# Loading images 11 to 29 of a streamed convolution whole instead of by halves

### What does this kernel compute?

```python
x: (32, 128, 96, 96) float32            # 32 images of 128 channels
v = group_norm(x, 32 groups)            # mean and variance of each image and group of 4 channels
f = relu(w1 @ v + b1)                   # 1x1 convolution, 128 -> 32 channels
pooled = max of v over a 3 x 3 grid of 32 x 32 blocks
g = relu(w1 @ pooled + b1)              # 9 taps for each of the 32 channels
W_dyn = wk * g + bk                     # a 3x3 kernel for each image
y = conv3x3(f, W_dyn, padding 1) + b_adap
out = x + w_fuse @ y + b_fuse           # 1x1 convolution, 32 -> 128 channels
```

### What does the change do?

The images 11 to 29 (halves 22 to 59) are each loaded by one transfer of 36864 bytes per partition. It is issued after the store of half h for odd h, where the second half's load stood before; the first half's load, which stood one store earlier, is gone. The one transfer waits until both halves' slots are stored, and counts on the semaphore of the first half's slot; whoever needs either half waits on that one. All other loads stay by halves or in two parts.

```diff
+WHOLE = range(11, 30)
...
+        def by_image(h):
+            return h // HALVES in WHOLE
+
+        def counted_on(h):
+            return h - h % HALVES if by_image(h) else h
+
         def loads(h):
-            return 16 * (h // SLOTS + (h % SLOTS >= HALVES))
+            s = counted_on(h)
+            return 16 * sum(1 for i in range(s % SLOTS, s + 1, SLOTS) if i >= HALVES and counted_on(i) == i)
...
                 if first < UPPER or not in_parts(h):
-                    eng.wait_ge(x_loaded[h % SLOTS], loads(h))
+                    eng.wait_ge(x_loaded[counted_on(h) % SLOTS], loads(h))
...
+            def load_image(m):
+                for k in range(HALVES):
+                    h = HALVES * m + k
+                    sp.wait_ge(x_stored[h % SLOTS], stored(h - SLOTS))
+                sp.dma_start(x_sb[:, m % NX, :], x_d[m]).then_inc(x_loaded[HALVES * m % SLOTS], 16)
...
                 elif DEEP < h < STEPS - SLOTS - 2:
-                    load(h - 2 + SLOTS)
+                    if not by_image(h - 2 + SLOTS):
+                        load(h - 2 + SLOTS)
+                    elif h % HALVES == 1:
+                        load_image((h - 2 + SLOTS) // HALVES)
```

### Where does the old version spend its time?

One profiled execution on the slowest core, in us unless ns is written; L12 is line 12 of the kernel. 1 busy time (PEld: TensorE's weight loads), 2 busy tenths in 40 slices (PEclk: granted clock), 3 DMA queues, 4 the chain that ended last, 5 costly groups with the idle time before them and its releaser, 6 DMA issues.

```text
span 726.7 us, 14467 instructions
## 1 busy us (share of the span) xinstructions
PE 644.5 (89%) x5794; PEld 265.5 (37%) x5794; DVE 684.9 (94%) x582; ACT 575.2 (79%) x702; POOL 573.7 (79%) x421
## 2 busy tenths in 40 slices
PE   1798999999999999999999998899998899999994
PEld 0333333343333334333333333333333333343341
DVE  6799999999999999999999999899899999899955
ACT  5877888888888888888888887788788788688730
POOL 6889888988888898888888977778877788788700
PEclk9999999999999999999999999999999999999998
DMA  9999999999999999999999999999999999999978
GB/s 355 422 422 429 429 425 429 430 422 434 426 431 430 428 431 428 431 429 428 430 431 429 429 425 432 431 430 428 428 430 430 431 427 430 414 417 350 408 311 305
DMA packets 25794, 303.51 MB, mean 418 GB/s; under 512 B 2624, under 2 KB 7552, under 8 KB 8448
## 3 DMA queue, kind: packets, MB, share of 16 engines
q1 hardware_dynamic: 25584, 302.46, 98.5%
q10 hardware_dynamic: 144, 0.13, 0.1%
HBM read 151.59 MB, written 150.99 MB: 416 GB/s over the span
## 4 chain that ended last, share of the span: by engine, by line
DVE 49%; DMA 31%; issue 6%; PE 5%; DVEq 0%; ACT 0%
DVE x_sb L499 28%; DVE strip_max L461 19%; DMA x_sb<-x_in 15%; DMA x_out<-x_sb 15%; PE c_ps L611 2%; PE ab_ps L588 1%; PE ab_ps L599 1%; DVE tapsel L487 1%; PE ab_ps L571 1%; DVE tapw L492 1%; DVE fbias L482 0%; DVE ref L472 0%; DVEq L70 0%; PE c_ps L618 0%; PE c_ps L627 0%
## 5 line engine op out<-in xcount | busy, mean ns | idle before, releaser
L499 DVE SCALAR_TENSOR_TENSOR x_sb<-c_ps,zbias,x_sb 128x1536 f32<-128x1536 f32 x190 | 342.1, 1800 | 10.7 <-PE c_ps L611 10.7
L461 DVE TENSOR_REDUCE strip_max<-x_sb 128x3 f32<-128x1536 f32 x192 | 332.4, 1735 | 0.2 <-DMA x_sb<-x_in 0.2
L306 POOL TENSOR_TENSOR sums<-sums,x_sb 128x1152 f32<-128x1152 f32 x120 | 317.2, 2643 | 13.2 <-POOL sums L306 0.4
L373 ACT ACTIVATE squares<-x_sb,ref 128x2304 bf16<-128x2304 f32 x128 | 282.6, 2208 | 45.5 <-DVE ref L472 26.6
L611 PE MATMUL c_ps<-fields,tapw 32*128 32x384 f32 x1520 | 182.7, 533 | 15.4 <-DVE x_sb L499 11.3
L306 POOL TENSOR_TENSOR sums<-x_sb 128x1152 f32<-128x1152 f32 x60 | 159.7, 2662 | 35.5 <-DMA x_sb<-x_in 35.5
L571 PE MATMUL ab_ps<-x_sb,w_fold 128*32 128x480 f32 (+2 forms) x1536 | 157.6, 536 | 4.1 <-ACT fields L409 1.2
L397 ACT ACTIVATE f_sb<-ab_ps,fbias 128x480 f32<-128x480 f32 (+1 forms) x192 | 119.6, 634 | 50.3 <-PE ab_ps L571 44.8
L588 PE MATMUL ab_ps<-f_sb,stw 128*32 128x392 f32 x1152 | 145.5, 514 | 1.3 <-ACT f_sb L397 1.3
L599 PE MATMUL ab_ps<-s_sb,const_sb 32*128 32x384 f32 x1152 | 137.6, 487 | 1.7 <-ACT s_sb L404 0.6
L611 PEld LDWEIGHTS c_ps<-fields,tapw 32*128 32x128 f32 x1520 | 65.5, 183 | 85.4 <-DVE x_sb L499 79.7
(11 more groups left out here) (52 smaller groups left out, 241.1 us busy)
## 6 DMA issues: line engine op xcount, KB each, us to landing
x_out<-x_sb SPq DMA_DIRECT2D x61, 2304.0 KB, 22.4
x_sb<-x_in SPq DMA_DIRECT2D x50, 2304.0 KB, 27.6
x_sb<-x_in SPq DMA_DIRECT2D x24, 1152.0 KB, 22.3
x_out<-x_sb SPq DMA_DIRECT2D x9, 768.0 KB, 5.5
x_sb<-x_in SPq DMA_DIRECT2D x6, 768.0 KB, 8.7
const_sb<-const_in SPq DMA_DIRECT2D x1, 352.5 KB, 10.6
const_sb<-const_in ACTq DMA_DIRECT2D x1, 128.0 KB, 5.3
w_sb<-w_in SPq DMA_DIRECT2D x1, 64.0 KB, 10.7
```

Of the source, the lines that this page charges most:

```text
L306: nc.gpsimd.tensor_tensor(to, quarter(h, 0) if j == 1 else to, quarter(h, j), ALU.add).then_inc(summed, 1)
L373: nc.scalar.activation(squares[:], half(h)[:, j * QPIX:(j + 1) * QPIX], ACT.Square, bias=ref[:, m % NX:m % NX + 1], scale=-1.0, accum_out= ...
L461: nc.vector.tensor_reduce(strip_max[:, p, :], blocks, AX.XY, ALU.max).then_inc(maxed, 1)
L499: nc.vector.scalar_tensor_tensor(part, c_banks(h, g)[:, :, 0:GPIX], zbias[:], part, ALU.add, ALU.add).then_inc(c_added, 1)
```

### How fast was the old version?

| what | before |
|---|---|
| time, median of 3 | 728.6 us |
| time of the profiled execution | 728.5 us |
| its span | 726.7 us |
| VectorE busy | 684.9 us (94%) |
| TensorE matmuls busy | 644.5 us (89%) |
| ScalarE, GpSimd busy | 575.2 us, 573.7 us (79% each) |
| read from HBM, written to it | 151.59 MB, 150.99 MB |
| share of 16 DMA engines taken by the large queue | 98.5% |
| bytes moved, mean over the span | 418 GB/s |
| chain that ended last | VectorE 49%, DMA 31%, issue 6%, TensorE 5% |

### Did it help?

Slower: a run takes 2.1% more time than it did.

The changed kernel took 744.31 us (median of 4 runs, 741.89 to 746.22) against 728.75 us for the kernel before on the same chip: a ratio of 1.0212, 95% interval 1.02 to 1.0224, 15.6 us more. The forecast was 739.3 us, range 735 to 745, so the time lies inside the range, 5 us above its middle value.

A forecast was written before the change was run, and what follows sets the result against it. The prediction took the DMA engines to set the pace mid-run and half 58's landing to fix the end. 728.6 + 11.0 for two more transfers = 739.6, less a little for longer rows: 739.3 us, range 735 to 745.

The forecast's parts named there:

- What bounds the kernel: DMA engines full at 429 GB/s from 400 to 620 us; the end hangs on half 58's landing by some 104 us.
- Two transfers, 11.0 us: Image 29 complete only after two more transfers of 2.36 MB: landing from 622.9 to about 633.9 us, 11.0 us later.
- The queue should stay full: Over the whole images, 22 us of transfers per two steps against VectorE's 21.2 us keeps stores early enough; no loss added.
- Longer rows give back 1 to 2 us: Loads of whole images with longer rows may run a little faster and give back 1 to 2 us.
- The rival, 8 to 10 us back by longer rows: Over 19 images, 36864-byte rows lift the rate 2%, ending near 729 us; chances: faster 0.03, within 0.2% 0.04.
- The forecast's lesser warning: If gaps open in the queue after all, each image adds some tenths of a us; hence the wide upper end.

The follow-up runs named there:

- the joint landing alone: Against the kernel before, all loads left in place; readers of a first half of images 11 to 29 also wait for the second half: 740.48 us, ratio 1.0162.
- the late place alone: Against the changed kernel, each whole image loaded as two half transfers back to back at the same place, each half waited for by itself: 735.07 us.
- whole images by short rows: Against the changed kernel, each whole image loaded by two transfers of 18432 bytes per partition back to back, still waited for as a whole: 744.35 us.

### Why was the prediction right in its direction and its main term, and 5 us short?

**Main cause.** The kernel became 15.6 us slower because the first half of an image counts as landed only together with the second, two transfers later in a queue that sets the pace. For the last whole image, 29, that landing went from 622.9 to 640.1 us, and all but 1.4 us of it reached the end. With the loads left in place and only the first half's readers made to wait for the second half, the kernel took 740.5 us against 728.6; with image 29 alone loaded whole it took 741.0 us. The forecast of 739.3 us had this; the measured 744.3 us hold a second term that it had put at nothing, 6.1 us of pace that the queue lost before that landing. The 1.4 us that did not reach the end are TensorE's clock, which fell behind this landing before and did not after.

**What bounds the kernel: right.** The forecast took the DMA engines as the limit in the middle of the run and the chain through the landing of half 58, the first half of image 29, as what fixes the end. After the change the chain goes through the landing of image 29 in the same way, and no later load stands in it, as forecast.

**Two transfers, 11.0 us: right.** The first half of image 29 was to land behind one more store and the second half's bytes, reckoned at 429 GB/s. The landings measure 11.1 us between half 58 and half 59. Image 29 alone moved its landing by 11.5 us, and the joint landing alone cost 11.8 us of time.

**"The queue should stay full": this step failed.** The sum had nothing for it, and 6.1 us were lost there. The second half of image 11 lands at 232.7 us instead of 229.3: a load is left out at that point, and the stretch from 204 to 232 us moves 372 GB/s instead of 429. That gap alone is nearly harmless. By image 19 the lag is down to 1.3 us, and a kernel that differs only in loading image 29 by halves had image 11 in at 230.6 us and was still 2.7 us late at image 19. But then the lag grows by 0.5 us an image, to 6.1 us at image 29 (640.1 against 634.0).

The forecast had compared the average work of two steps, 22 us of transfers against 21.2 us of VectorE, and read a full queue from it. What it left out is what lets each load go. Before, that was the landing of an older store, which frees the slot. The chain of before, just ahead of the last load that it waits for (start, us, what):

```profile
566.34 28.60 DMA x_out<-x_sb
...
594.96 27.92 DMA x_sb<-x_in
```

From 368 to 620 us SyncE waited 118.4 us for such landings, besides 117.6 us for VectorE's adds. In the changed kernel the first wait is gone, and only VectorE's adds let a load go. SyncE's waits from 368 to 620 us (us in total, times, longest), before:

```profile
SPq L232 <- DMA x_out<-x_sb: 118.4, 22, 6.8
SPq L236 <- DVE x_sb L499: 117.6, 23, 8.3
```

and after:

```profile
SPq L253 <- DVE x_sb L519: 236.1, 22, 13.1
```

The chain of the changed kernel then runs from one load's landing through two steps of compute to the issue of the load after next, and through that load:

```profile
524.11 24.45 DMA x_sb<-x_in
...
570.08 23.69 DMA x_sb<-x_in
...
614.24 1.74 DVE x_sb L519
...
616.00 0.33 SPq L253
...
616.43 23.69 DMA x_sb<-x_in
```

From a landing to the next issue in this chain it is 21.5 us (548.6 to 570.1) and 22.7 us (593.8 to 616.4), and the load takes some 24 us more. The last three laps took 46.0, 45.2 and 46.4 us for two images each, where the loads of the kernel before took 44.8. So the two terms that the forecast had set side by side, compute and transfers, come one after the other in this chain, and their sum is just longer than the time that the queue needs.

How much stands in the queue goes with it, but loosely. The median time of a store to its landing, and GB/s from 400 to 620 us, are 22.4 us and 429 before, 21.9 and 429 with image 11 alone, 20.8 and 429 with image 29 alone, 18.0 and 426 with the late place alone, 17.5 and 422 with the joint landing alone, 16.2 and 415 with images 11 to 28 whole, 15.4 and 413 with whole images by short rows, 14.5 and 416 after the change. The lowest depth is not the lowest rate. No run held the landing fixed and varied the depth alone, so that a shallow queue by itself costs pace is not shown.

**Longer rows give back 1 to 2 us: not seen.** The sum had taken only 0.3 us off for it. With the same places and the same joint landing but rows of 18432 bytes the kernel took 744.35 us (743.35 to 746.29), with rows of 36864 bytes 744.31 us (741.89 to 746.22). A gain of 1 or 2 us would lie within this spread. The Trainium skill says (Perfetto Trace Analysis, DMA Optimizations) that larger transfers saturate the memory better, with transfers under 2 KB as its case; between rows of 18 and 36 KB per partition these runs show no gain. The same section says that splitting a transfer may let some of the work start sooner, and the two runs that differ only in the semaphores agree: 735.1 us with the halves waited for singly, 744.35 us with the two waited for together.

**The rival, 8 to 10 us back by longer rows,** fell with that: such a gain would show against this spread. The forecast's lesser warning, that gaps could add some tenths of a microsecond for each image, came in part: 0.5 us for each of the last ten images, while before them the lag had shrunk. The upper end of the range was set for it.

**A later expectation failed too.** With images 11 to 28 whole and image 29 by halves, 733 us were expected and 742.99 measured. That expectation took the delay to belong to image 29 only. VectorE runs 10.6 us a step and the loads land 11.2 us apart, so what any late whole image takes from VectorE's lead comes back by 0.6 us a step at most. Image 11 loaded whole and no other, far from the end, cost 0.9 us.

### What carries over to other kernels?

In a kernel that streams through a queue which is always full, look at a transfer's place in the queue and at the moment when its first reader may start before the length of its rows: merging two loads moves the first half's landing behind everything that now stands before the second's. Reckon that shift in transfers, by the spacing of landings in the trace, and find the last place where the chain waits for a load, for the same edit costs 12.2 us there and 0.9 us where the readers still have a lead. Then ask what lets each load go. If it is compute that waited for an earlier load, add up that lap, landing to compute to issue to landing, and compare it with the time that the queue needs for the same loads: nearly equal averages of work do not keep a queue full.

### What did the runs show of the hardware?

The bytes per window overstate the pace of landings. The windows of before have 429 GB/s, by which a step of 4.72 MB would take 11.0 us. Its loads from half 21 at 207.1 us to half 59 at 634.0 us land 426.9 / 38 = 11.23 us apart, which is 420 GB/s. One reason may be that a load counts only when the slowest share of it is in. The Trainium skill (DMA: Bandwidth & Descriptors, section Why a DMA increments its semaphore by 16 and not by 1) has it that the engines of a transfer finish independently and only the full count means that all data is there. That some engines run ahead of others here is not shown.

A wait for a load can also cost clock, and that is where the changed kernel gets its 1.4 us back. Before, TensorE waited 1.4 us for half 58, the first half of image 29, took up work at 623.0 us, and the granted clock then fell, to 0.57 in the mean of 624 to 628 us. In the changed kernel TensorE waited 1.9 us for image 29 and the clock stayed at 1.00. The windows behind the landing, and the same 18 matmuls (start, us) in them, before:

```profile
624.00:628.00 4.00, 4.00 (x26) 0.95 (x18) 3.48 (x4) 2.31 (x2) 3.44 (x8) 0.57 1.00 426
```
```profile
624.38 3.87 PE L588 MATMUL ab_ps<-f_sb,stw 128*32 128x392 f32 x18
```

and after:

```profile
640.00:644.00 4.00, 3.75 (x34) 1.70 (x38) 2.33 (x5) 2.00 (x1) 3.54 (x5) 1.00 0.97 410
```
```profile
641.62 2.18 PE L608 MATMUL ab_ps<-f_sb,stw 128*32 128x392 f32 x18
```

The 1.7 us between them cover the 1.4 us between 103.8 and 102.4 us from landing to end. With the late place alone and with the joint landing alone the clock stayed at 1.00 there too, and it was 102.3 us from landing to end. What decides whether the clock falls after so short a wait is not shown.

The wait of 12 us that image 29 alone brings shows it plainly. The windows of the wait and behind it have the granted clock fall to 0.50, the lower level of 1.2 GHz, after TensorE had ended its last matmul at 623.2 us, and stay there while it takes up work again:

```profile
612.00:624.00 12.00, 10.22 (x100) 3.85 (x92) 12.00 (x9) 11.40 (x16) 7.96 (x3) 1.00 0.99 421
624.00:628.00 4.00, 0.00 (x0) 0.00 (x0) 0.85 (x2) 0.00 (x0) 0.00 (x0) 0.78 0.99 424
628.00:632.00 4.00, 0.00 (x0) 0.00 (x0) 0.00 (x0) 0.00 (x0) 0.00 (x0) 0.50 0.97 415
632.00:636.00 4.00, 1.45 (x8) 1.45 (x12) 0.00 (x0) 0.00 (x0) 1.52 (x1) 0.50 1.01 429
636.00:640.00 4.00, 4.00 (x23) 0.96 (x18) 2.79 (x4) 2.31 (x2) 3.01 (x8) 0.51 1.03 438
640.00:644.00 4.00, 4.00 (x38) 1.97 (x36) 3.28 (x3) 3.19 (x4) 3.86 (x3) 1.00 1.02 431
```

VectorE resumes 2.8 us after the landing (634.4 to 637.2), against 1.6 us in the kernel before (622.9 to 624.5) and in the changed one (640.1 to 641.8). The time from the landing to the end of the span is 104.3 us there and 102.4 us in the changed kernel. The Trainium skill (TensorE: Matmul & The Clock Gate, section What's actually happening) has the same two levels, and that an idle engine falls to the lower one; this trace agrees, at 0.50 after the long wait.
